# Transposing queries and keys once in fp32 and placing their bf16 parts by DMA

### What does this kernel compute?

```python
# layer 0, attention: 16 query heads, 4 key/value heads, head size 16
h = rmsnorm(x);  q, k, v = h @ w_q, h @ w_k, h @ w_v
q, k = rope(q), rope(k)                       # pairs (even, odd) rotated by position
logits = q @ k.T / 4, causal;  x = x + softmax(logits) @ v @ w_o
# then a mixture of 8 experts (top 2), added to x
# layer 0, second mixture: 7 routed experts (top 3) + 1 shared, silu(x@w1)*(x@wg) @ w2
# layer 1: linear attention with relu(q), relu(k), head size 32; then a feed-forward with ternary weights
```

### What does the change do?

The rotation writes its two halves into rows reordered so that the 256 query columns of each tile make two transposes of 128 columns and the keys share one. Twelve fp32 transposes per iteration (3 groups `rot` of 4) replace 80 in bf16. The three bf16 parts are then made after the transpose, by ScalarE and VectorE (`rot`, `mid`), and twelve DMAs of 16 partitions each, six for queries (2 KB runs) and six for keys (1 KB runs), put them into the six row groups of `qT` and `kT`; eight are issued by SyncE and four by ScalarE. The first pass waits for all twelve. Six expert steps instead of four follow the rotation, twelve follow the new splits (eight stood between the old splits and transposes, three among the transposes), and four instead of five stand in each eleven groups of the first pass. The selection of banks in the ring follows the new list of uses.

```diff
+Q_PARTS, K_PARTS = (0, 0, 0, 1, 1, 2), (0, 1, 2, 0, 1, 0)
+ROT = (2, 0, 1)
...
-             + [(("kt", g), "dve") for g in range(HKV)]
-             + [(("qt", i), "dve" if i in QT_DVE else "act") for i in range(HQ // 2)]
+             + [(("rot", i), "dve") for i in ROT]
...
-PLACES = dict(w1=0, w2=32, start=1, qkv=1, rope=4, split0=5, split1=3, qt=(2, 5, 7), p1=(1, 3, 5, 7, 9),
+PLACES = dict(w1=0, w2=32, start=1, qkv=1, rope=6, rot=12, p1=(1, 3, 6, 8),
...
+    body += [("rot", i) for i in ROT]
+    body += [("mid", i) for i in ROT]
+    experts(PLACES["rot"])
...
+        def place_k(eng, s):
+            eng.dma_start(kT[s * HD:(s + 1) * HD, :, :], parts[K_PARTS[s]][rot_rows(2), 2, :]).then_inc(qk_in, 16)
+        def place_q(eng, s):
+            eng.dma_start(qT[s * HD:(s + 1) * HD, :, :].rearrange("c (h i) l -> c h (i l)", i=2),
+                          parts[Q_PARTS[s]][:, 0:2, :].rearrange("p i l -> p (i l)")).then_inc(qk_in, 16)
...
+            def place_high(b):
+                sp.wait_ge(split_h, 3 * b + 3)
+                for s in range(PARTS):
+                    if K_PARTS[s] == 0:
+                        place_k(sp, s)
+                for s in range(PARTS):
+                    if Q_PARTS[s] == 0:
+                        place_q(sp, s)
+            def place_low(b):
+                sp.wait_ge(split_l, 3 * b + 3)
+                place_k(sp, 2)
+                place_q(sp, 5)
...
+                    elif name == "rot":                                     # ScalarE
+                        bank, n = wait_full(act, RING1, 0, b, (name, k)), rot_rows(k)
+                        act.activation(parts[0][n, k, :], bank[n, :], ACT.Copy).then_inc(split_h, 1)
+                    elif name == "mid":
+                        n = rot_rows(k)
+                        wait_done(act, RING1, 0, b, ("rot", k))
+                        act.activation(parts[1][n, k, :], rest[n, k, :], ACT.Copy).then_inc(split_m, 1)
+                        if k == ROT[-1]:
+                            act.wait_ge(split_m, 3 * b + 3)
+                            hold(act, held[0])
+                            for s in range(PARTS):
+                                if K_PARTS[s] == 1:
+                                    place_k(act, s)
+                                if Q_PARTS[s] == 1:
+                                    place_q(act, s)
...
+                        for i in ROT:                                       # GpSimd; VectorE alike, with half 0
+                            place, one = rotated(i, 1, dst)
+                            ins = pool.tensor_tensor(place, one, rotated(i, 1, tmp)[1], ALU.add)
+                        ins.then_inc(rope_im, 1)
...
+                    elif name == "rot":                                     # VectorE
+                        bank, n = wait_full(dve, RING1, 0, b, (name, k)), rot_rows(k)
+                        dve.wait_ge(split_h, 3 * b + ROT.index(k) + 1)
+                        emptied(dve.tensor_tensor(rest[n, k, :], bank[n, :], parts[0][n, k, :], ALU.subtract),
+                                RING1, 0, (name, k))
+                    elif name == "mid":
+                        n = rot_rows(k)
+                        dve.wait_ge(split_m, 3 * b + ROT.index(k) + 1)
+                        dve.tensor_tensor(parts[2][n, k, :], rest[n, k, :], parts[1][n, k, :], ALU.subtract)\
+                           .then_inc(split_l, 1)
...
-                    elif name == "kt":                                      # TensorE
...
+                    elif name == "rot":
+                        if k == ROT[0]:
+                            pe.wait_ge(rope_re, b + 1)
+                            pe.wait_ge(rope_im, b + 1)
                         bank = take_bank(pe, RING1, 0, b, (name, k))
                         for t in range(NT):
+                            ins = pe.transpose(bank[:, t * P:(t + 1) * P], rot_in(t, k), idf[:, :])
                         ins.then_inc(a_full[0], 1)
                     elif name == "p1":
                         if k == 0:
-                            wait_done(pe, RING1, 0, b, ("kt", HKV - 1))
-                            wait_done(pe, RING1, 0, b, ("qt", HQ // 2 - 1))
-                            wait_done(pe, RING1, 0, b, ("qt", HQ // 2 - 2))
+                            pe.wait_ge(qk_in, 16 * 2 * PARTS * (b + 1))
```

More of the change, by code:

```diff
@@ L71 @@
 P2_LAST = [max(n for n, (g, kb, _) in enumerate(P2) if NT * g + kb == s) for s in range(HQ)]
-QT_DVE = (1, 3, 5)
-ACT_TILES = 2
+ROT = (2, 0, 1)
 AV_LAG = 2
@@ L230, in build @@
         rt = [mem(f"rt{i}", [P, NT, QK // 2], F32, att) for i in range(2)]
-        ks = mem("ks", [P, NT, HKV, PARTS, HD], BF16, att)
         vaug = mem("vaug", [P, NT, HKV, 32], F32, att)
@@ L245, in build, with rot_rows, rot_in @@
         union = mem("union", [P, 2 * REP * L], F32, first)
[L246 to L253, removed]
+        parts = [union[:, s * 3 * L // 2:(s + 1) * 3 * L // 2].bitcast(BF16).rearrange("p (i l) -> p i l", i=3)
+                 for s in range(3)]
+        rest = union[:, 9 * L // 2:9 * L // 2 + 3 * L].rearrange("p (i l) -> p i l", i=3)
+        def rot_rows(i):
+            return slice(0, P) if i < 2 else slice(P - HKV * HD, P)
+        def rot_in(t, i):
+            end = (i + 1) * P if i < 2 else QK
+            return rq[:, t, end - P:end]
         PT = [v.rearrange("p (j q) -> p j q", j=REP) for v in
@@ L330, in build @@
         a_free = [{w: sem(f"a_free_{w}{i}") for w in ("act", "dve")} for i in (1, 2)]
-        rope_re, rope_im, split_h, split_r, split_m, split_l = map(
-            sem, ["rope_re", "rope_im", "split_h", "split_r", "split_m", "split_l"])
+        rope_re, rope_im, split_h, split_m, split_l, qk_in = map(
+            sem, ["rope_re", "rope_im", "split_h", "split_m", "split_l", "qk_in"])
         neg_in, negm_ready, sel_done, av_done, o_out, ao_hi = map(
@@ L361, in rope_views @@
         def rope_views(i):
-            def pairs(v):
-                return v.rearrange("p t (h c two) -> p t h c two", c=HD // 2, two=2)
-            src, dst = pairs(qkv[:, :, :]), pairs(rq[:, :, :])
+            src = qkv[:, :, :].rearrange("p t (h c two) -> p t h c two", c=HD // 2, two=2)
             shape = [P, NT, HQ + HKV, HD // 2]
@@ L369, in rope_views, with rotated @@
             tmp = rt[i][:, :, :].rearrange("p t (h c) -> p t h c", c=HD // 2)
-            return src[:, :, :, :, 0], src[:, :, :, :, 1], cos, sin, dst[:, :, :, :, i], tmp
+            own = union[:, 2048 * i:2048 * i + NT * QK // 2].rearrange("p (t h c) -> p t h c", t=NT, c=HD // 2)
+            return src[:, :, :, :, 0], src[:, :, :, :, 1], cos, sin, own, tmp
+        def rotated(i, half, v):
+            dst = rq[:, :, i * P:min(QK, (i + 1) * P)].rearrange(
+                "p t (c two h) -> p t h c two", two=2, c=HD // 2)[:, :, :, :, half]
+            if i == 2:
+                return dst, v[:, :, HQ:HQ + HKV, :]
+            return dst, v[:, :, 0:HQ, :].rearrange("p t (h i) c -> p t h i c", i=2)[:, :, :, i, :]
         O_CREDIT = 4
@@ L807, in _ @@
                 load_columns((xc_h, xc_l), b + 1, xc_in)
+                place_high(b)
+                place_low(b)
                 load_expert(sp, 0, b, 2)
@@ L810, in _ @@
             load_expert(sp, 0, B - 1, 1)
+            place_high(B - 1)
+            place_low(B - 1)
             load_expert(sp, 0, B - 1, 2)
@@ L1028, in _ @@
                         pool.wait_ge(pool_body1, b + 1)
-                        pool.tensor_tensor(dst, dst, tmp, ALU.add).then_inc(rope_im, 1)
+                        for i in ROT:
+                            place, one = rotated(i, 1, dst)
+                            ins = pool.tensor_tensor(place, one, rotated(i, 1, tmp)[1], ALU.add)
+                        ins.then_inc(rope_im, 1)
                     elif name == "av":
@@ L1135, in _ @@
                         chain(dve.tensor_tensor(tmp, odd, sin, ALU.mult))
[L1136 to L1154, removed]
-                           .then_inc(split_l, 1)
-                    elif name == "kt":
[L1157 to L1164, removed]
@@ new lines, in _ @@
+                        for i in ROT:
+                            place, one = rotated(i, 0, dst)
+                            ins = dve.tensor_tensor(place, one, rotated(i, 0, tmp)[1], ALU.subtract)
+                        ins.then_inc(rope_re, 1)
+                    elif name == "rot":
[7 more added lines that the diff above has]
+                        dve.tensor_tensor(parts[2][n, k, :], rest[n, k, :], parts[1][n, k, :], ALU.subtract)\
+                           .then_inc(split_l, 1)
@@ L1336, in _ @@
                                                    for c in range(DK)]).then_inc(a_full[0], 1)
-                    elif name == "kt":
-                        if k == 0:
-                            pe.wait_ge(split_l, b + 1)
+                    elif name == "rot":
+                        if k == ROT[0]:
```

(5 more changed lines are left out.)

### Where does the old version spend its time?

How to read it: one execution, slowest core, us unless ns; L and a number is a source line. 1 busy time by engine, 2 the same in 40 slices (tenths; PEclk the granted TensorE clock), 3 DMA queues, 4 the chain that set the end, 5 groups by cost and what they waited for, 6 DMA issues and landing times.

```text
span 875.4 us, 16080 instructions
## 1 busy us (share of the span) xinstructions
PE 783.5 (90%) x5208; PEld 617.1 (70%) x5208; DVE 553.7 (63%) x1099; ACT 382.6 (44%) x686; POOL 371.2 (42%) x308
## 2 busy tenths in 40 slices
PE   3799989799989799989799989789999958999995
PEld 2578737688837687837687727568888846888885
DVE  7868814568814668804668814579768784755755
ACT  4352285362285351285351384343543424444442
POOL 6424332524342523332533432134544425856855
PEclk9999999999999999999999999899999987999998
DMA  6201010101010101010001000400010001101100
GB/s 225 85 1 37 2 40 1 50 1 37 1 39 1 50 1 37 1 39 1 2 1 37 3 19 1 168 19 19 18 36 18 1 1 48 51 24 72 48 24 24
DMA packets 12088, 28.08 MB, mean 32 GB/s; under 512 B 2112, under 2 KB 4736, under 8 KB 11776
## 3 DMA queue, kind: packets, MB, share of 16 engines
q1 hardware_dynamic: 10448, 24.29, 8.0%
q0 software_dynamic: 576, 2.10, 0.7%
q10 hardware_dynamic: 1008, 0.88, 0.3%
HBM read 16.57 MB, written 2.10 MB: 21 GB/s over the span
## 4 chain that ended last, share of the span: by engine, by line
PE 66%; issue 11%; DVE 10%; POOL 7%; ACT 2%; DMA 2%; SPq 1%; DVEq 0%; POOLq 0%; ACTq 0%
PE PS L421 40%; PE PS L1397 5%; PE PS L1366 4%; PE PS L1387 4%; PE PS L1497 3%; PE PS L1518 3%; PE PS L1364 2%; POOL hid_l L531 2%; PE PS L1351 1%; DVE xn L619 1%; DVE hid_t L525 1%; DVE st L608 1%; DMA qT<-negT 1%; DVE oTs L1186 1%; POOL rt L1027 1%
## 5 line engine op out<-in xcount | busy, mean ns | idle before, releaser
L531 POOL TENSOR_TENSOR hid_l<-hid_t,hid_h 128x512 fp32r<-128x512 f32 x96 | 132.3, 1378 | 284.2 <-ACT hid_h L518 283.9
L421 PE MATMUL PS<-xTh,Wh 128*128 128x512 f32 x384 | 165.4, 431 | 18.8 <-DVE hid_t L525 13.8
L421 PE MATMUL PS<-xTh,Wl 128*128 128x512 f32 x384 | 153.6, 400 | 0.0
L421 PE MATMUL PS<-xTl,Wh 128*128 128x512 f32 x384 | 153.1, 399 | 0.0
L518 ACT ACTIVATE hid_h<-hid_t 128x512 fp32r<-128x512 f32 x96 | 60.6, 632 | 175.3 <-DVE hid_t L525 140.0
L543 DVE SCALAR_TENSOR_TENSOR acc<-PS,comb,acc 128x256 f32<-128x256 f32 x256 | 108.8, 476 | 40.8 <-PE PS L421 37.1
L421 PE MATMUL PS<-Wh,hid_h 128*128 128x256 f32 x384 | 114.7, 299 | 8.3 <-POOL hid_l L531 8.2
L512 ACT ACTIVATE hid_t<-PS 128x512 f32<-128x512 f32 x96 | 57.1, 595 | 132.0 <-PE PS L421 131.9
L525 DVE TENSOR_TENSOR hid_t<-hid_t,PS 128x512 f32<-128x512 f32 x96 | 65.7, 684 | 76.8 <-PE PS L421 75.3
L1173 DVE TENSOR_REDUCE mx<-PS 128x1 f32<-128x384 f32 (+3 forms) x176 | 104.0, 634 | 8.6 <-PE PS L1366 8.3
L421 PE MATMUL PS<-Wl,hid_h 128*128 128x256 f32 x384 | 108.9, 283 | 0.0
(11 more groups left out here) (223 smaller groups left out, 1515.2 us busy)
## 6 DMA issues: line engine op xcount, KB each, us to landing
wraw<-w_ffn_dram SPq DMA_DIRECT2D x9, 768.0 KB, 4.3
wraw<-w_moe_dram SPq DMA_DIRECT2D x8, 384.0 KB, 3.2
acc<-x_dram SPq DMA_DIRECT2D x4, 512.0 KB, 7.2
xc_h<-xTh SPq DMA_DIRECT2D x4, 512.0 KB, 3.2
xc_l<-xTl SPq DMA_DIRECT2D x4, 512.0 KB, 3.8
traw<-w_tern_dram SPq DMA_DIRECT2D x1, 2048.0 KB, 9.2
xd_h<-xTh SPq DMA_DIRECT2D x4, 512.0 KB, 3.2
xd_l<-xTl SPq DMA_DIRECT2D x4, 512.0 KB, 3.8
```

Of the source, the lines that this page charges most:

```text
L421: ins = eng.matmul(psum, lhs, rhs, start=first and n == 0, stop=last and n == 3 * len(pairs) - 1)
L531: eng.tensor_tensor(hid_l[n % 2][m][:, :], hid_t[h % 2][:, :], hid_h[n % 2][m][:, :].bitcast(F32), ALU.subtract).then_inc(s["lo_done"], 1)
```

### How long did it take before?

| | |
|---|---|
| median of three runs | 880.95 us |
| profiled execution | 877.0 us |
| its span | 875.4 us |
| TensorE busy | 783.5 us (90%) |
| VectorE busy | 553.7 us (63%) |
| ScalarE busy | 382.6 us (44%) |
| GpSimd busy | 371.2 us (42%) |
| granted TensorE clock, mean | 0.977 |
| chain that ended last, TensorE's share | 66% |

### What was predicted before the run?

TensorE was taken to set the pace between rotation and first pass; 3.4 us saved per iteration, 13.6 in four, with pass loss and idle saving about cancelling and transfers in time, gave 868 us, range 858 to 880.

### What happened to the run time?

Change in run time: +0.74%.

The changed kernel takes 884.98 us (median of eight runs, 882.05 to 890.08) against 880.65 us for the kernel before in the same rounds: a ratio of 1.0074, 95% interval 1.0045 to 1.0102. It is slower, by 0.74%. The profiled execution took 882.05 us, that of the kernel before 877.0.

A forecast was written before the change was run, and what follows sets the result against it.

The forecast's parts named there:

- The transposes: Ahead of the first pass, 12 fp32 transposes replace 80 bf16: net about 3.4 us less TensorE work per iteration, 13.6 in four.
- need about 5 us: Twelve transfers before the first pass, about 1.9 MB, land in time under twelve expert steps covering 17 us.
- some 370 GB/s: Rate assumed for the twelve transfers, from column loads showing 131 GB/s at a DMA share of 0.35.
- the strongest way to the other side: Transfers writing 16 partitions land 7 us after the expert steps, costing 28 us, about 895; slower by over 0.3%: 0.15.
- 0.5 to 1.5 us lost: In the first pass, per iteration: four expert steps instead of five give VectorE less slack; four products run without steps between.
- 1 us of idle saved: Ahead of the first pass, fewer VectorE and ScalarE evictions and copies save perhaps 1 of 4.2 us TensorE idle per iteration.
- the wait behind the rotation: Ahead of the first pass, the wait for GpSimd's share of the rotation was forecast to stay; no size given.

### Why was the prediction wrong?

The prediction was 868 us, faster; the kernel went from 880.65 to 884.98 us, slower. **The main cause is the time that the transfers take, paid in the expert steps that they tie up.** To put 1.97 MB into `qT` and `kT`, 16 partitions per transfer, takes 18 us from the first issue to the last landing in each iteration, at about 109 GB/s. Twelve of the 50 expert steps have to stand over that, and the first pass, where steps give VectorE time for its row maxima, was left with four fewer (two of these now follow the rotation, one stands over the transfers and one at the end of the iteration). The new spread of steps alone, put into the kernel before, costs 12.2 us in four iterations, nearly all that the transposes save (14.3). ScalarE's issues of four of the transfers cost 6.7 more, and 2.2 us are still waited for the transfers themselves.

That the steps could not simply go back is shown by two kernels with one order. With five steps in each eleven groups of the pass, as before the change, and eight over the transfers instead of twelve, the kernel took 900.94 us and waited 19.8 us for the transfers; in that same order with the transfers cut to an eighth of the query packets and a quarter of the key packets, it took 869.81 us and waited for none. (The short kernel leaves out most of the queries and keys.) So the gain existed, but not with transfers that take this long. Two things were not run. One is the changed kernel's own order with short transfers: by the terms above it would save 2.2 us of wait and some of the 6.7, so most of the loss would stay until the steps went back as well. The other is an order that takes the pass's four steps from the end of the iteration alone, where five stand.

**The transposes: right.** 3.4 us less TensorE work per iteration was forecast, for 12 transposes in fp32 instead of 80 in bf16. The twelve advance TensorE by 1.22 us, so it is 3.6, or 14 us in four iterations.

**Twelve transfers that "need about 5 us" and are covered at no cost: the step that failed.** They take 18 us. The rate, some 370 GB/s, was read from the column loads, and for them it is right: in the kernel before they move 379 GB/s while the DMA engines are busy throughout. But it was carried over to other transfers. Those loads go within SBUF, from 128 partitions in runs of 2 KB, as the transfers of the queries do; they write 128 partitions, and the new ones 16 each. The trace of the changed kernel shows 109 GB/s between 314.0 and 332.2 us of the third iteration, with the DMA engines shown as fully busy in the middle of it, and 1.97 MB need 18 us at that rate. The prediction named a rate far below that of the loads as the strongest way to the other side, but priced it only as lateness, seven microseconds after the steps. That price did not come: the twelve steps do cover the transfers but for 2.2 us in all four iterations. The bill came as the steps' absence elsewhere.

The Trainium skill, page "SBUF — State Buffer", section "Door 1: The DMA port swizzle", says that a transfer to partitions 0 to 15 reaches 4 of 16 ports and levels off at about 109 GB/s, against 436 for all 128 partitions. This trace agrees with its 109 GB/s in the mean over the chain, which holds a slow end (75 from 328 us on); before that, with several transfers to different groups of 16 partitions under way, it shows 125 (320 to 328 us) and 150 (316 to 320 us). No run here spread the rows over more partitions, so that the ports are the reason is not shown.

**"0.5 to 1.5 us lost" in the pass, cancelled by 1 us of idle saved: the term that was mis-sized most, put at nothing and worth 7.8 us.** The new spread of steps, put alone into the kernel before, made it 1.36% slower (ratio 1.0136), 3.06 us in an iteration. 1.6 us of it are in the pass itself (37.1 us where 41.26 less four steps is 35.6); 1.2 are behind it up to the last transposes of the attention (34.82 against 33.58), and the rest in the end of the iteration. The loss was looked for only inside the pass. The saving did come, as 1.1 us per iteration of waits on the old copies. But the wait behind the rotation stayed (2.78 us in the third iteration against 2.56), and new ones came behind ScalarE and for the transfers, so that TensorE idles no less ahead of the pass.

**ScalarE's issues were not in the sum at all.** Its four issues take 2.6 us in one iteration and 4.9 in another, and its next SiLU stands behind them; TensorE waits 6.7 us for it in all. Removing this alone does not help: with all twelve issues on SyncE that wait is gone, the wait for transfers grows from 2.2 to 11.1 us, the passes behind it run at a lower clock (0.92 to 0.96), and the kernel takes 889.71 us.

The account up to the end of the fourth attention, with the profiled executions: transposes −14.3 us (3.6 times four), waits on the old copies gone −4.4 (3.1 for `kT`, 1.3 for `qT`), spread of steps +12.2, stall behind ScalarE +6.7, wait for transfers +2.2, the waits for VectorE's products in the expert steps +2.4 (16.2 against 13.8) and for GpSimd's low parts −1.2 (7.0 against 8.2), together +3.6. The last product of that stretch ends 3.5 us later than before. That fit is closer than its terms: 12.2 is four times one iteration, and the iterations of the run that it comes from are 2.8 to 5.3 us longer than before. Another 1.5 us appear in the stages after the loop, which the change does not touch; their cause stays open. The mean clock of the two profiled executions is the same within 0.001 (0.977 before, 0.976 after), so the half-speed stretch after the stall in the first iteration is no net loss there: the kernel before has one too, at another place. The timed runs of the changed kernel had 0.960 to 0.976, and the two slowest (889.82 and 890.08 us) 0.960 and 0.962; whether part of the 4 us between the medians lies there is not shown, as the two profiled executions are 5.05 us apart at the same clock.

### What carries over to other kernels?

A transfer that replaces engine work adds a chain of issue, transfer and landing, and that chain has to be covered by work which may be covering something else already; price the covering work where it is taken from. Read a DMA rate from transfers that write as many partitions, not from any transfer with the same packet size: here 2 KB runs into 128 partitions moved 379 GB/s, and 1 and 2 KB runs into 16 moved 125. When removing each of two waits alone and both together gives nothing, look for one chain that sets the length of the whole stretch, and shorten that chain itself in a run, even at the cost of leaving work out.

### What did the hardware show that was not expected?

- Transfers of 1 and 2 KB runs into 16 partitions kept the DMA engines' shown share at 1.08 while moving 125 GB/s (320 to 328 us of the changed kernel); the column loads moved 379 GB/s at 1.02 (298.0 to 300.5 us of the kernel before). A share near one is not a rate.
- Issuing a transfer took ScalarE 0.6 us at first and up to 2.11 us when earlier ones were still under way, and SyncE up to 2.23 us. With the transfers cut short (an eighth of the query packets, a quarter of the key packets) ScalarE's four issues took 0.52 to 0.63 us each in the third iteration.
- After an idle time of 3.38 us TensorE's granted clock was 0.50 (its 1.2 GHz level), and back at 1.00 in the window from 64 us on, as the windows of the first iteration of the changed kernel show (us; busy time of TensorE, its weight loads, VectorE, ScalarE and GpSimd; granted clock, DMA share, GB/s):

```profile
56.00:60.00 4.00, 3.45 (x8) 2.77 (x9) 1.47 (x3) 1.61 (x4) 2.55 (x2) 0.50 1.07 160
60.00:64.00 4.00, 4.00 (x19) 3.48 (x19) 0.70 (x2) 0.75 (x2) 0.49 (x1) 0.65 1.01 121
64.00:68.00 4.00, 4.00 (x25) 3.51 (x24) 1.55 (x3) 1.20 (x2) 0.80 (x1) 1.00 0.03 4
```

- A long wait of the pass on transfers cost twice. In the kernel with eight steps over them, which waited 19.8 us, the waits were 1.6, 6.1, 6.1 and 5.9 us. The pass behind the first ran at a granted clock of 1.00; the three others ran at a mean of 0.95 (the second at 0.50 in its first 3.6 us) and were 1.9 us longer each.
